# Matmuls whose products nothing reads, taken out of the start of two local-attention stages

### What does this kernel compute?

```python
x = x + _L0_attn_a_ref(_layernorm(x, axis=-1), ...)
x = x + _L0_ffn_ref(_layernorm(x, axis=-1), ...)      # stage l
x = x + _L0_attn_b_ref(_layernorm(x, axis=-1), ...)
x = x + _L0_ffn_ref(_layernorm(x, axis=-1), ...)      # stage m

def _layer(x, wqkv, qs, ksc, wo, lg, lb, w1, b1, w2, b2):
    h = shift_token(x)
    q, k, v = jnp.split(h @ wqkv, 3, axis=-1)
    ...
    q = l2norm(q) * qs
    k = l2norm(k) * ksc
    q, k = rotary_xpos(q, k)
    o = local_attention(q, k, v)
    x = x + o @ wo
    h = shift_token(x)
    h = (h - mu) / jnp.sqrt(var + 1e-05) * lg + lb
    a, g = jnp.split(h @ w1 + b1, 2, axis=-1)
    return x + (a * jax.nn.gelu(g, approximate=False)) @ w2 + b2
```

### Which lines change?

The six places in round 0 and the two ahead of the loop at which `keep_clock` stands are left out, 14 calls' worth of matmuls in each of the two local stages. Those of round LAST + 1, and those of the other stages, stay.

```diff
-                keep_clock(pe, w, ps[:, QK, :], 2)
                 turn_in(0)
-                keep_clock(pe, w, ps[:, QK, :], 2)
                 for t in range(LAST + 3):
...
                     project(job(t, 0), 0)
                     if t == 0:
                         turn_in(1)
-                        keep_clock(pe, w, ps[:, FF, :], 2)
...
                     project(job(t, 0), 1)
-                    if t == 0:
-                        keep_clock(pe, w, ps[:, FF, :], 3)
                     turn_probs(job(t - 1, 0), 1, 0)
...
                     project(job(t, 1), 0)
-                    if t == 0:
-                        keep_clock(pe, w, ps[:, FF, :], 1)
                     turn_probs(job(t - 1, 0), 1, 1)
...
                     project_values(job(t, 0), 0)
-                    if t == 0:
-                        keep_clock(pe, w, ps[:, FF, :], 2)
                     narrow(t - 2, 0)
...
                     turn_queries(job(t, 0), 0)
-                    if t == 0:
-                        keep_clock(pe, w, ps[:, FF, :], 1)
                     project_out(job(t - 1, 0))
                     scores(job(t, 0), 0)
                     turn_queries(job(t, 0), 1)
-                    if t == 0:
-                        keep_clock(pe, w, ps[:, FF, :], 1)
                     if t == 0 and prepare:
                         small_products()
```

### What did one profiled run look like?

How to read it: one execution, slowest core, us unless ns; L and a number is a source line. 1 busy time by engine, 2 the same in 40 slices (tenths; PEclk the granted TensorE clock), 3 DMA queues, 4 the chain that set the end, 5 groups by cost and what they waited for, 6 DMA issues and landing times. The chain is left out here.

```text
span 2346.9 us, 51495 instructions
## 1 busy us (share of the span) xinstructions
PE 2225.1 (95%) x18434; PEld 1311.0 (56%) x18434; DVE 1811.2 (77%) x4295; ACT 1527.4 (65%) x3710; POOL 1335.6 (57%) x1128
## 2 busy tenths in 40 slices
PE   5999999999889999999999889998899999999997
PEld 3665666666545566565655534433556566565664
DVE  5788887877668888888888625565888888888884
ACT  4666666666547766767666557773676766766764
POOL 4665665666456666667776500002666676677673
PEclk8999999999999999999999999999999999999999
DMA  5000000000000000000000000000000000000000
GB/s 150 1 1 1 1 1 1 1 1 2 1 1 1 2 1 2 1 2 2 2 2 1 2 1 1 1 1 1 1 2 1 2 2 1 2 6 10 6 6 14
DMA packets 14527, 14.16 MB, mean 6 GB/s; under 512 B 3210, under 2 KB 12100, under 8 KB 14276
## 3 DMA queue, kind: packets, MB, share of 16 engines
q1 hardware_dynamic: 13172, 9.76, 1.5%
q10 hardware_dynamic: 1104, 1.11, 0.2%
HBM read 8.77 MB, written 2.10 MB: 5 GB/s over the span
## 5 line engine op out<-in xcount | busy, mean ns | idle before, releaser
L588 ACT ACTIVATE a_ex<-a_sc,a_neg_max 128x256 f32<-128x256 f32 x512 | 256.1, 503 | 150.9 <-DVE a_neg_max L679 150.8
L865 POOL TENSOR_TENSOR a_pr<-a_ex,a_inv 128x512 f32<-128x512 f32 x256 | 261.2, 1042 | 99.2 <-DVE a_inv L690 99.2
L1670 POOL TENSOR_TENSOR l_pr<-l_pr,l_inv 128x512 f32<-128x512 f32 x128 | 132.6, 1042 | 150.9 <-DVE l_inv L1502 150.8
L1670 POOL TENSOR_TENSOR m_pr<-m_pr,m_inv 128x512 f32<-128x512 f32 x128 | 132.6, 1042 | 137.9 <-DVE m_inv L1502 137.7
L679 DVE CUSTOM_DVE_ANT_0 a_sc<-a_ps,bias_a 128x256 f32<-128x256 f32 x512 | 193.0, 414 | 0.2
L848 POOL TENSOR_TENSOR a_qk<-a_r 128x512 f32<-128x512 f32 x80 | 102.4, 1280 | 138.0 <-DVE a_r L654 137.9
L1638 POOL TENSOR_TENSOR m_qk<-m_r 128x1024 f32<-128x1024 f32 x64 | 151.0, 2359 | 49.1 <-PE m_ps L1012 28.9
L1638 POOL TENSOR_TENSOR l_qk<-l_r 128x1024 f32<-128x1024 f32 x64 | 151.0, 2359 | 48.6 <-PE l_ps L1012 29.2
L1939 ACT ACTIVATE b_hidden<-b_ps,b_b 128x1024 f32<-128x1024 f32 x128 | 141.1, 1112 | 30.4 <-PE b_ps L1812 29.7
L1321 ACT ACTIVATE l_pr<-l_ps,l_neg_max 128x128 f32<-128x128 f32 x512 | 144.5, 378 | 12.7 <-DVE l_neg_max L1493 12.4
L443 PE MATMUL a_ps<-a_kT,a_qT 64*128 64x256 f32 x1024 | 147.1, 406 | 4.1 <-DVE a_neg_max L679 3.3
(11 more groups left out here) (278 smaller groups left out, 5844.3 us busy)
## 6 DMA issues: line engine op xcount, KB each, us to landing
out<-x SPq DMA_DIRECT2D x8, 256.0 KB, 2.3
wqkv_l<-in_L_ffn_wqkv SPq DMA_DIRECT2D x1, 1536.0 KB, 8.3
w_l<-in_L_ffn_w SPq DMA_DIRECT2D x1, 682.0 KB, 9.8
wqkv_a<-in_L_attn_a_Wq ACTq DMA_DIRECT2D x1, 512.0 KB, 7.5
wo_a<-in_L_attn_a_Wo SPq DMA_DIRECT2D x4, 128.0 KB, 6.6
rot_l<-const_rope_l SPq DMA_DIRECT2D x2, 256.0 KB, 8.1
wo_l<-in_L_ffn_wo SPq DMA_DIRECT2D x1, 512.0 KB, 9.4
x<-in_L_attn_a_x ACTq DMA_DIRECT2D x1, 256.0 KB, 3.8
```

What stands on the lines that cost most here:

```text
L588: nc.scalar.activation(ex[:, i % 2, k, e, :], sc[:, i % 2, k, e, :], ACT.Exp, bias=neg_max[:, i % 2, k, e:e + 1], scale=-1.0, accum_out=to ...
L865: nc.gpsimd.tensor_tensor(pr[:, u % 4], ex[:, i % 2, k], inv[:, i % 2, k, :].unsqueeze(2).broadcast_to((P, 2, T)), ALU.mult).then_inc(s["p ...
L1670: nc.gpsimd.tensor_tensor(pr[:, n % 2, e], pr[:, n % 2, e], inv[:, n % 2, e, :].unsqueeze(2).broadcast_to((P, 4, P)), ALU.mult).then_inc(s ...
```

### What were the times without the change?

| what | value |
|---|---|
| time, median of 3 runs | 2347.32 us (2347.12 to 2348.94) |
| the profiled execution's own time | 2348.74 us |
| its span | 2346.9 us |
| matmuls busy | 2225.1 us, 95% |
| vector engine busy | 1811.2 us, 77% |
| scalar engine busy | 1527.4 us, 65% |
| GpSimd busy | 1335.6 us, 57% |
| `keep_clock` in stage l, from 629.7 us on | 19.4 us in the groups of instructions under its line (592 ns median of one), x40 |
| `keep_clock` in stage m, from 1609.0 us on | 40 instructions, 592 ns median of one, 1192 ns longest |

### Did it help?

The edit hardly moved the run time (+0.43%).

The changed kernel took 2358.55 us (median of 5 runs, 2355.26 to 2362.12), and the kernel before 2347.32 us; the ratio is 1.0043, with a 95% interval of 1.003 to 1.0056. A later measurement of the same two kernels, told under the experiments, gave 2354.34 against 2348.07 us, ratio 1.0023 (1.0013 to 1.0032). So the change costs 6 to 11 us, and how much of that a measurement shows varies from one set of executions to the next.

A forecast was written before the change was run, and what follows sets the result against it. Steady rounds were taken as TensorE-bound, a local stage's first round as a chain across engines; about +5 us a stage (7 to 8 less 2.7), eased to +3.5, twice, made +7 us: 2354 us, between 2344 and 2361 us.

The forecast's parts named there:

- about +5 us a stage: First round of a local stage: with every first projection, turn and score at 1.2 GHz, its end comes 7 to 8 us later, less 2.7.
- +3.5 us a stage, twice: Both local stages: some of the first round is still granted full clock, so +3.5 us each, +7 us in all.
- the way to no loss that the prediction named: Low clock falls mostly into waits for vector and scalar engines, or is soon raised again; 2.7 us partly kept, 2344 us.
- a gain of about 2.7 us a stage at unchanged clock: Removed calls on the first round's path: about 0.8 us behind first turn, 0.9 at 651.90, 1 around first scores.
- the 0.8 us that I had read from the rows: Behind the first turn, where the copies are done before the four matmuls at 633.30 end: about 0.8 us gained.
- The step that expected the clock to fall: First round without the calls has waits of 2 to 4 us, so most first projections, turns and scores run at 1.2 GHz.

### Why was the prediction right, and where its parts were off?

The prediction was 2354 us, 7 us above before, in a range of 2344 to 2361 us, and "slower by over 0.2%" had the largest chance. The changed kernel took 2358.55 us against 2347.32 (ratio 1.0043, 1.003 to 1.0056) in one measurement, 11.2 us more, and 2354.34 against 2348.07 (ratio 1.0023, 1.0013 to 1.0032) in another, 6.3 us more. The direction and the mechanism were right; that the second measurement falls within 1 us of the forecast is in part luck, as the steps below show.

**The main cause** is TensorE's clock. The removed matmuls kept it at 2.4 GHz through first rounds in which the engine otherwise waits for the vector engine, GpSimd and the scalar engine. Without them, in the traced executions, the granted clock was 0.64 instead of 1.00 from 629 to 660 us, and 0.58 instead of 0.93 from 1609 to 1640 us. The projections, which stand on the chain, took 3.4 to 3.8 us instead of 1.9. Two runs show that it is the clock and not the emptier queue. With only those seven calls left out behind which the engine waits anyway, the kernel took 2356.26 us, about as long as with all fourteen out. In that run a projection behind 3.13 us of idle time, with the clock still full, took 1.98 us, as long as behind 1.41 us in the kernel before; so the idle time alone cost nothing there. With every call replaced by one-column matmuls, TensorE was busier than before (27.46 of 31 us), but at a clock of 0.67, and the kernel took 2368.7 us; these matmuls' own longer time is part of that.

**The step "about +5 us a stage", with the first three projections, the turns and the scores all at 1.2 GHz,** was right in its chain and short mainly by one term. Up to the first scores stage l was 4.0 us late. The nearly columnless small products, which I had left out of the sum, then took 4.72 instead of 2.55 us, so that the stage came to 7.7 us, in the execution that kept the low clock that long. The steady rounds behind it added nothing.

**The step "+3.5 us a stage, twice"** came near the measured sums of 11.2 and 6.3 us, but neither stage behaved like that. With the calls out of stage l alone the kernel took 2347.63 us, ratio 1.0001 (0.9991 to 1.001); with them out of stage m alone, 2354.13 us, ratio 1.0021 (1.0011 to 1.0031). What I had missed is that stage l of the kernel before already paid for a low clock in the same round: its fourth projection took 3.38 us, and the values behind a 2.3 us wait 1.96 us. With the calls out, the low stretch came earlier and was over ahead of the small products in the traced execution; the same two groups took 1.96 and 1.13 us, and of 3.9 us of delay only 0.85 us were left. That is close to the way to no loss that the prediction named, a full clock that is soon back, which it had put at 2344 us. Stage m had less of this kind to win back: one projection, 3.57 us before and 1.88 us with the calls out of m.

**The step "a gain of about 2.7 us a stage at unchanged clock"** was read rightly, but the clock doesn't stay unchanged. With the seven calls on the chain left out and the waiting ones kept, the one traced execution has both cases. In stage m the clock stayed full until just ahead of the second round, and 2.2 us of the 2.7 were there. In stage l 0.7 us came back behind the first turn, close to the 0.8 us that I had read from the rows; then the clock fell at the first values, the first scores took 1.95 instead of 1.07 us, and nothing was left. Even in stage m the next projection ran at the low clock and left 0.9 us. The kernel took 2350.21 us, ratio 1.0007 (0.9997 to 1.0017), instead of the 2342 us that the sum gives. So in the median the calls on the chain about pay for themselves.

**The step that expected the clock to fall** came true, but two of its readings were too strong. It had the removed calls at over half of TensorE's busy time from 640 to 650 us; they were 3.76 of 7.81 us, just under half. And it took the low clock behind a wait of 2.32 us in stage l (1.96 us for two matmul instructions) for a sign of what such waits bring. That was one case: in stage m of the same execution the same two took 1.12 us behind the same wait, and the clock fell only in the projection behind them (3.57 us). Neither enters the sum of the prediction.

**Why measurements of the same kernel differ.** Where the full clock returns is not the same in each execution: stage m's first scores took 1.07 us in the trace of the change and 1.95 us in that of the kernel with the calls out of stage m alone, from the same program in that stage. The whole change and the kernel with the calls out of stage l alone are the same program up to the start of stage m, and stage l's small products took 4.72 us in the trace of one and 2.55 us in that of the other. By the Trainium skill, page "TensorE: Matmul & The Clock Gate", Part 1: The HAM clock gate, the hardware judges activity on a clock of its own that does not start with the kernel, so that one kernel shows a varying number of matmuls at the low clock. These traces agree in the second half, by the pairs of numbers just given; what the hardware goes by no run here shows. In stage l the two traced outcomes are a loss of about 1 us and of about 7.5 us. Nine of ten runs with the calls out of stage l alone lay within 2346.72 to 2348.94 us and one at 2355.86 us, at a lower mean clock (0.985 against 0.988 to 0.990), which fits these two outcomes, though only one of the ten was traced. That both measurements of the whole change (11 and 6 us) are draws from such a mixture is my reading; five and ten runs don't settle the shares, nor whether the two stages' outcomes are independent: in both traces of the whole change stage l's head lost about 7.5 us and stage m's 1.3, where stage m's alone lost 5.4.

### What carries over to other kernels?

Matmuls that nothing reads can be worth more than they cost where TensorE waits on a chain of other engines: place them behind issues whose wait is longer than they are, and look at the granted clock of the stretch and not at the busy share. Here that was worth 6 to 11 us of 2347. Judge each by two numbers, the idle time that follows it and what the real matmuls of the chain would gain or lose at the other clock; those that cost no time by themselves may carry most of the worth, as leaving out those seven alone cost 7.8 us here. An effect of a few us that hangs on the clock has to be timed over many executions, because each one gets its own low stretches, and a single trace shows one of the outcomes.

### What did the runs show of the hardware that I had not expected?

A busy engine and a full clock were not the same thing: in the same stretch of stage l TensorE was busy 27.46 of 31 us at a granted clock of 0.67 in one kernel, and 25.05 of 31 us at 1.00 in another.

The length of a wait alone didn't tell the clock behind it: two matmul instructions behind 2.32 us of idle time took 1.96 us in stage l and 1.12 us in stage m of one execution, and a projection behind 3.13 us was still at full clock (1.98 us) in the run without the waiting calls.

One-column matmul instructions pay for the low clock nearly in full: 24 of them took 4.72 us there and 2.55 us at the full clock, though they have hardly any columns to stream.
